# A language-model tower on one core: rolled loops written out, the order of the steps on each engine laid out anew, two loads issued earlier

**Profiler page.** The page is one execution under the profiler, slowest core; times in us unless marked ns, Lnnn a source line. Parts: engine busy times, 40 slices in busy tenths (PEclk is TensorE's granted clock), DMA queues, the critical chain, the costliest instruction groups (busy, mean ns, idle before and its releaser), DMA issues.

```text
span 440.7 us, 14461 instructions
## 1 busy us (share of the span) xinstructions
PE 381.9 (87%) x4208; PEld 281.3 (64%) x4208; DVE 371.4 (84%) x1558; ACT 320.0 (73%) x803; POOL 310.1 (70%) x530
## 2 busy tenths in 40 slices
PE   0237899999999999999999998916789999999996
PEld 0115567777676777677776776615667777777764
DVE  5386589999999999999999988983358999999895
ACT  1134599998898899889888888714358888888763
POOL 5366448777877877787778766675677888888541
PEclk9999999999999999999999999965559999999999
DMA  1733323000000000000000000000000100000111
GB/s 38 232 100 103 109 80 77 29 1 0 0 0 0 0 0 0 0 0 0 0 0 1 1 1 3 2 0 1 0 1 2 25 12 24 12 24 13 27 25 37
DMA packets 13790, 10.80 MB, mean 24 GB/s; under 512 B 9345, under 2 KB 11585, under 8 KB 13633
## 3 DMA queue, kind: packets, MB, share of 16 engines
q1 hardware_dynamic: 13760, 10.45, 8.6%
HBM read 8.33 MB, written 2.11 MB: 24 GB/s over the span
## 4 chain that ended last, share of the span: by engine, by line
PE 40%; DVE 30%; issue 12%; ACT 6%; POOL 6%; DMA 2%; DVEq 1%; ACTq 1%; POOLq 0%; SPq 0%
PE ps_t L753 5%; ACT x L438 4%; PE ps_t L760 4%; DVE hTl L1102 4%; PE ps_x L820 4%; PE ps_dn L706 3%; DVE prod L1113 3%; PE ps_t L596 3%; DVE H L999 2%; PE ps_t L746 2%; DMA W<-weights 2%; PE ps_up L678 2%; PE ps_up L679 2%; PE ps_dn L805 2%; DVE bn_moe L942 2%
## 5 line engine op out<-in xcount | busy, mean ns | idle before, releaser
L489 ACT ACTIVATE hT<-ps_up,W 128x512 f32<-128x512 f32 x128 | 87.1, 682 | 12.0 <-PE ps_up L679 8.9
L378 POOL TENSOR_TENSOR H<-H,prod 128x256 f32 (+1 forms) x64 | 52.0, 813 | 32.4 <-DVE prod L1113 28.6
L706 PEld LDWEIGHTS ps_dn<-W,hT 128*128 128x128 f32 x512 | 67.4, 192 | 5.6
L706 PE MATMUL ps_dn<-W,hT 128*128 128x64 f32 x512 | 64.1, 268 | 0.0
L380 POOL TENSOR_TENSOR H<-H,prod 128x256 f32 (+1 forms) x64 | 48.6, 760 | 8.3 <-POOL H L378 3.5
L678 PE MATMUL ps_up<-XS,w_hi 128*128 (+1 forms) x128 | 49.7, 388 | 0.0
L679 PE MATMUL ps_up<-XS,w_lo 128*128 (+1 forms) x128 | 49.3, 385 | 0.0
L1113 DVE TENSOR_TENSOR prod<-ps_dn,CW 128x512 f32<-128x512 f32 x64 | 44.0, 688 | 2.3 <-POOL H L380 0.7
L1102 DVE TENSOR_TENSOR hTl<-hT,hTh 128x512 f16<-128x512 f32 x64 | 44.7, 700 | 0.0
L495 ACT ACTIVATE hTh<-hT 128x512 f16<-128x512 f32 x64 | 40.0, 625 | 0.3
L438 ACT ACTIVATE x<-H,nmr_att,rstd_att 128x64 f32 (+1 forms) x64 | 23.0, 429 | 17.6 <-POOL nmr_att L370 8.8
(11 more groups left out here) (226 smaller groups left out, 1334.3 us busy)
## 6 DMA issues: line engine op xcount, KB each, us to landing
tok_b<-tok SPq DMA_DIRECT2D x16, 256.0 KB, 3.0
pos_b<-pos_scratch SPq DMA_DIRECT2D x16, 128.0 KB, 3.2
out<-H SPq DMA_DIRECT2D x16, 128.0 KB, 2.0
W<-weights SPq DMA_DIRECT2D x1, 1740.0 KB, 8.7
W<-weights SPq DMA_DIRECT2D x1, 161.0 KB, 2.2
tok_i<-tok SPq DMA_DIRECT2D x1, 32.0 KB, 2.1
tok_ci<-tok_cols SPq DMA_DIRECT2D x1, 32.0 KB, 2.0
emb_last<-emb_tail SPq DMA_DIRECT2D x1, 24.0 KB, 2.0
```

The costliest lines, as they stand in the source:

```text
L378: pool.tensor_tensor(Hg3(m), Hg3(m), prod[:, k, :, 0, :], ALU.add).then_inc(sum_a, 1)
L489: act.activation(hT[:, e % 4, :], ps_up[e % 2][:, :], ACT.Gelu, bias=w("b1")[:, e:e + 1], scale=1.0 / WS).then_inc(gelu_rdy, 1)
L706: last = pe.matmul(ps_dn[p % 2][:, c:c + D], hid[:, s * T:(s + 1) * T], wgt, start=False, stop=True, skip_group_check=True)
```

**Starting point.**

| what | value |
|---|---|
| time, median of 3 runs | 443.03 us (441.75 to 443.18) |
| the profiled execution's own time | 442.56 us |
| its span in the profile | 440.7 us |
| TensorE (PE) busy | 381.9 us, 87% |
| VectorE (DVE) busy | 371.4 us, 84% |
| ScalarE (ACT) busy | 320.0 us, 73% |
| GpSimd (POOL) busy | 310.1 us, 70% |
| chain that ended last | PE 40%, DVE 30%, issue 12%, ACT 6%, POOL 6%, DMA 2% |
| granted TensorE clock | full, except 5 to 6 tenths from about 290 to 330 us |

**Task.**

```python
pos  = (length - t * mask) * mask                  # per token; length = tokens that are not 0
pe   = emb_table[pos]                              # [64, 128, 64]
pe   = pe / max(sqrt(sum(pe * pe, axis=1)), 1e-12)
rel  = equal(tok_i, tok_j) * lower_triangle * mask_i * mask_j
h    = einsum('bji,bjh->bih', rel / rel.sum(-2), pe @ W_in.T) + b_oah

# tanh RNN: h_new = tanh(x W_ih' + h W_hh' + b); it steps over the first axis (64 steps, 128 columns)
h   += rnn(layernorm(h))
# mixture of 8 experts: softmax gate, the best two experts of each token
h   += sum_e cw[:, e] * (gelu(x @ W1[e] + b1[e]) @ W2[e] + b2[e])      # x = layernorm(h)
# attention with x as queries, keys and values, inside each sequence
h   += softmax(x @ x.T / 8) @ x                                       # x = layernorm(h)
# router: one of 32 small experts for each token
h   += relu(relu(x @ F1[i] + f1[i]) @ F2[i] + f2[i])                   # i = argmax(x @ R + r)
```

**Modification.**

`run` writes out all rounds instead of rolling the middle ones, and SyncE's two loops are written out as well. SyncE issues the token rows of group 0 and the late weights (1740 KB) before it waits for the positions; the position rows still follow the position store. In all eight step lists the steps stand in a new order, with some lags changed. In the back half TensorE's round now begins with the steps of the routed experts and ends with `context`, and all its lags are smaller by one or two. GpSimd's longest lag in the back half is 6 instead of 10. No step is added or taken away. The diff below leaves out the lists of GpSimd's front, of ScalarE, of TensorE's front and of VectorE's back, which are reordered in the same manner.

```diff
--- before.py
+++ after.py
@@ -250,14 +250,10 @@
 
 
 
-            for i in range(top + 1):
+            for i in range(NG + top):
                 round_(i)
                 if i < len(between) and between[i]:
                     between[i]()
-            with eng.Fori(top + 1, NG) as i:
-                round_(i)
-            for i in range(NG, NG + top):
-                round_(i)
 
         def step(work, g, *args):
@@ -277,25 +273,31 @@
             sp.dma_start(W[:, 0:early], weights[:, 0:early]).then_inc(w_ld, 16)
             sp.dma_start(emb_last[:, :], emb_tail).then_inc(w_ld, 16)
 
+            tok_flat = tok.rearrange("b t -> (b t)")
+
+            def load_tokens(g):
+                sp.dma_start(tok_b[:, bass.ts(g, GT)], tok_flat[bass.ts(g, GT)].partition_broadcast(P)).then_inc(grp_ld, 16)
+
+            load_tokens(0)
+            sp.dma_start(W[:, early:], weights[:, early:]).then_inc(w_late, 16)
+
             sp.wait_ge(pos_steps, 8)
             sp.dma_start(pos_dram, pos_h[:, :]).then_inc(pos_st, 16)
             sp.wait_ge(pos_st, 16)
-            tok_flat = tok.rearrange("b t -> (b t)")
             pos_flat = pos_dram.rearrange("b t -> (b t)")
 
-            def load_group(g):
-                sp.dma_start(tok_b[:, bass.ts(g, GT)], tok_flat[bass.ts(g, GT)].partition_broadcast(P)).then_inc(grp_ld, 16)
+            def load_positions(g):
                 sp.dma_start(pos_b[:, bass.ts(g, GT)], pos_flat[bass.ts(g, GT)].partition_broadcast(P)).then_inc(grp_ld, 16)
 
-            load_group(0)
-            sp.dma_start(W[:, early:], weights[:, early:]).then_inc(w_late, 16)
-            with sp.Fori(1, NG) as g:
+            load_positions(0)
+            for g in range(1, NG):
 
                 sp.wait_ge(grp_ld, g * 32)
-                load_group(g)
+                load_tokens(g)
+                load_positions(g)
 
             out_v = out.rearrange("b t d -> t b d")
-            with sp.Fori(0, NG) as g:
+            for g in range(NG):
                 sp.wait_ge(fin_rdy, g + 1)
                 sp.dma_start(out_v[:, bass.ts(g, GS), :], Hg3(g)).then_inc(out_st, 16)
             sp.wait_ge(out_st, 16 * NG)
...
@@ -420,13 +422,13 @@
                 pool.tensor_tensor(Hg(f), Hg(f), y[:, :], ALU.add).then_inc(fin_rdy, 1)
 
             def back(i):
-                step(rstd_of, i - 4, "att", x3_rdy)
-                step(rstd_of, i - 6, "ffn", x4_rdy)
-                step(normalise_ffn, i - 6)
-                step(finish, i - 10)
-                step(add_context, i - 5)
-
-            run(pool, back, 10)
+                step(add_context, i - 2)
+                step(rstd_of, i, "att", x3_rdy)
+                step(rstd_of, i - 2, "ffn", x4_rdy)
+                step(normalise_ffn, i - 2)
+                step(finish, i - 6)
+
+            run(pool, back, 6)
 
         @block.scalar
         def _(act):
...
@@ -823,22 +825,22 @@
                 last.then_inc(f2_mm, 1)
 
             def back(i):
-                step(scores, i - 2)
-                step(first, i - 6, 3)
-                step(turn_route, i - 5)
-                step(router, i - 4)
-                step(context, i - 2)
-                step(second, i - 6, 0)
-                step(first, i - 5, 0)
-                step(second, i - 6, 1)
-                step(second, i - 6, 2)
-                step(first, i - 5, 1)
-                step(turn_x3, i - 1)
-                step(second, i - 6, 3)
-                step(first, i - 5, 2)
-                step(turn_x4, i - 3)
-
-            run(pe, back, 6)
+                step(first, i - 5, 3)
+                step(second, i - 5, 0)
+                step(first, i - 4, 0)
+                step(second, i - 5, 1)
+                step(turn_x3, i)
+                step(first, i - 4, 1)
+                step(second, i - 5, 2)
+                step(turn_x4, i - 2)
+                step(scores, i)
+                step(second, i - 5, 3)
+                step(first, i - 4, 2)
+                step(router, i - 2)
+                step(turn_route, i - 3)
+                step(context, i)
+
+            run(pe, back, 5)
 
         @block.vector
         def _(dve):
@@ -1116,51 +1118,51 @@
 
             def front(i):
                 step(top2, i - 5, 11)
+                step(softmax8, i - 5, 5)
+                step(top2, i - 5, 12)
+                step(hidden_low, i - 5, 1)
                 step(hn_low, i - 2)
                 step(weigh, i - 6, 3)
-                step(top2, i - 5, 12)
-                step(degree, i - 2)
-                step(softmax8, i - 5, 5)
-                step(inverse_degree, i - 2)
-                step(high_half, i - 4, x2, x2_parts, x2_rdy, xsT_mm, hi2_rdy)
                 step(softmax8, i - 5, 6)
                 step(softmax8, i - 5, 7)
+                step(degree, i - 2)
+                step(inverse_degree, i - 2)
                 step(embedded, i - 2)
+                step(high_half, i - 4, x2, x2_parts, x2_rdy, xsT_mm, hi2_rdy)
                 step(softmax8, i - 5, 8)
                 step(low_half, i - 4, x2, x2_parts, hi2_rdy, x2p_rdy)
                 step(weigh, i - 5, 0)
-                step(hidden_low, i - 5, 3)
                 step(stats_in, i - 2, "rnn", h1_rdy)
                 step(stats_out, i - 2, "rnn")
-                step(one_hot, i)
                 step(top2, i - 4, 0)
                 step(top2, i - 4, 1)
-                step(hidden_low, i - 5, 5)
                 step(top2, i - 4, 2)
                 step(top2, i - 4, 3)
+                step(hidden_low, i - 5, 3)
+                step(top2, i - 4, 4)
+                step(equal_tokens, i - 1, 0)
+                step(hidden_low, i - 5, 5)
+                step(equal_tokens, i - 1, 1)
+                step(equal_tokens, i - 1, 2)
+                step(top2, i - 4, 5)
                 step(weigh, i - 5, 1)
-                step(equal_tokens, i - 1, 0)
-                step(top2, i - 4, 4)
-                step(weigh, i - 5, 2)
+                step(top2, i - 4, 6)
                 step(add_states, i - 3)
+                step(one_hot, i)
                 step(softmax8, i - 4, 0)
                 step(stats_in, i - 3, "moe", h2_rdy)
-                step(top2, i - 4, 5)
-                step(stats_out, i - 3, "moe")
-                step(top2, i - 4, 6)
-                step(hidden_low, i - 5, 7)
                 step(softmax8, i - 4, 1)
                 step(top2, i - 4, 7)
+                step(weigh, i - 5, 2)
+                step(stats_out, i - 3, "moe")
+                step(hidden_low, i - 5, 7)
+                step(top2, i - 4, 8)
+                step(equal_tokens, i - 1, 3)
                 step(softmax8, i - 4, 2)
-                step(top2, i - 4, 8)
-                step(equal_tokens, i - 1, 1)
+                step(top2, i - 4, 9)
                 step(softmax8, i - 4, 3)
-                step(top2, i - 4, 9)
-                step(equal_tokens, i - 1, 2)
-                step(hidden_low, i - 4, 1)
+                step(top2, i - 4, 10)
                 step(softmax8, i - 4, 4)
-                step(top2, i - 4, 10)
-                step(equal_tokens, i - 1, 3)
 
             run(dve, front, 6, (prepare_up, None, prepare_down))
...
```

More of the change, by code:

```diff
@@ L393, in front @@
             def front(i):
+                step(expert_sum, i - 5, 1)
+                step(rstd_of, i - 3, "moe", x2_rdy)
+                step(expert_sum, i - 5, 2)
+                step(expert_sum, i - 5, 3)
                 step(expert_sum, i - 4, 0)
                 step(rstd_of, i - 1, "rnn", x1_rdy)
-                step(expert_sum, i - 4, 1)
                 step(scale_w_in, i)
[L398 to L402, removed]
+            run(pool, front, 5, (prepare_router, prepare_first))
             def add_context(a):
@@ L497, in front @@
             def front(i):
+                step(hidden_high, i - 4, 3)
+                step(gelu, i - 4, 4)
+                step(tanh, i - 2, 2)
                 step(xs_out, i - 3)
-                step(tanh, i - 2, 2)
+                step(gelu, i - 4, 5)
+                step(pe_squares, i)
+                step(tanh, i - 2, 3)
+                step(hidden_high, i - 4, 5)
+                step(logit_tanh, i - 3)
                 step(gelu, i - 4, 6)
-                step(pe_squares, i)
+                step(normalise, i - 1, "rnn", x1, x1T_mm, x1_rdy)
                 step(gelu, i - 4, 7)
-                step(tanh, i - 2, 3)
+                step(pe_out, i)
                 step(hidden_high, i - 4, 7)
-                step(logit_tanh, i - 3)
                 step(gelu, i - 3, 0)
-                step(normalise, i - 1, "rnn", x1, x1T_mm, x1_rdy)
+                step(x1T_out, i - 1)
                 step(gelu, i - 3, 1)
-                step(pe_out, i)
                 step(hidden_high, i - 3, 1)
+                step(hn_out, i)
                 step(gelu, i - 3, 2)
-                step(x1T_out, i - 1)
-                step(hn_out, i)
-                step(gelu, i - 3, 3)
```

(58 more changed lines are left out.)

**Predicted.** TensorE and VectorE were taken as nearly full in the front half, TensorE as full in the back half. The terms summed as 443.0 - 2.3 - 2.5 + 0.5 = 438.7 us, with a range of 431.5 to 444.0 us.

**Outcome.** The edit cost 2.3% of the run time.

The changed kernel takes 452.73 us (median of 4 runs, 451.04 to 453.08), the kernel before in the same measurement 442.39 us. The ratio is 1.0226 with a 95% interval of 1.0192 to 1.0260: slower by some 10 us. The profiled execution took 453.08 us, its span is 451.4 us against 440.7 us.

A forecast was written before the change was run, and what follows sets the result against it.

The forecast's parts named there:

- the one-hot compare: Front half, VectorE's nine rolled rounds: written out it falls from 602 to 350 ns, 0.25 us a round, gaining 2.3 us.
- VectorE's idle time: Front half: the new order takes back half of VectorE's 0.55 us of idling a round, gaining 2.5 us over nine rounds.
- The start: Kernel start: position rows come 2 us later behind 1740 KB in flight, of which about 0.5 us is left as loss.
- The back half: Back half: TensorE is busy for all of a 7.3 us round and its work stays, so nothing is won; filling and draining cost the same.
- The strongest way to slower: Position rows 3.5 us late, TensorE waiting 0.2 us in 16 back rounds, only the one-hot's gain against: 447 us; slower 0.15.

**Why the prediction was wrong.**

The forecast was 438.7 us, faster by 4.3 us, and the kernel became slower by 10 us, to 452.73 us. **The cause is the new order of the steps in the front half's four lists.** With these lists put back and all else of the change kept, the kernel took 442.9 us, as before the change. Of the forecast's terms the two gains, for the one-hot compare and for VectorE's idle time, failed, and a term for TensorE's clock was missing. The loss has two parts.

- **TensorE's clock, about 6.9 us of the 10.7 us of span in the profiled executions.** In the changed kernel TensorE stays at its lower level (1.2 GHz) until about 70 us, before until about 58 us, and falls to it once more for 7 us at the end of the front half. Eight filler matmuls (2.9 us) in a spot where TensorE waits for 0.7 us anyway brought the upper level from 57 us on; the span fell from 451.4 to 444.5 us, although nothing useful was added. In time that is 446.3, 446.3, 450.7 and 454.5 us in four runs against 451.0 to 453.1 us, so the size is less sure than the direction. The Trainium skill's page "TensorE: Matmul & The Clock Gate", section "What's actually happening", says that the lower level is the default and that activity releases it; the filler run agrees. But activity alone does not tell the moment: by the profile TensorE was busy for all of 60 to 70 us in the changed kernel, and stayed at the lower level. 3.4 us of the 6.9 us were there by the fifth group, and that part is shown: with no filler, but two steps moved on GpSimd, the upper level also came early, by 59.5 us, and the stretch from VectorE's fourth `hn_lo` (the low half of the projected embedding) to the fifth fell from 20.8 to 16.2 us (16.4 us with the fillers). Most of the rest came at the end of the front half, where the clock no longer fell. What makes it fall there is not shown: TensorE was as little busy there in the filler run (2.78 of 5 us against 3.02), and the mean granted clock differs between runs of one kernel. With the front lists put back two of ten runs showed 0.942 and 0.945 instead of 0.953 to 0.954 and took 447.6 and 446.4 us.
- **A longer full round, about 3.4 us.** A round takes 15.43 us instead of 15.10 us, over some eleven rounds (the lag grows from 5.0 us at the fifth group to 8.4 us at the last). No single step of it was found. With GpSimd's deviation for the RNN moved ahead of an expert sum, TensorE's 0.5 us wait for `x1` (the normalised input of the RNN) turned into one for the scaled projection weights (15.57 us); with these moved ahead too it turned into one for VectorE's `hn_lo` (15.52 us). That the order makes the round is shown, by 15.16 us with the lists put back; which part of it does is open.

Point by point:

- *The one-hot compare (the embedding lookup's 128x512 operand) was to gain 2.3 us: 602 ns in the rolled rounds, 350 ns written out.* This step failed. The times were right, the cause was not: with the lists of before, all rounds written out, it takes 696 ns. It is long where it starts during an add of GpSimd: 0.70 us in that kernel at 188.79 us, in an add from 188.61 us on that lasts 0.73 us; 0.76 us in the kernel before at 81.67 us, in a round that was written out already, in an add from 81.56 us on. The latter could have been read in advance. It is short where no add runs beside it. The new order freed it, 342 ns, and `x_parts` (412 to 938 ns) and `cand` (178 to 718 ns) grew instead; both now start during an add of GpSimd (176.41 us in one from 176.30 us on, 186.50 us in one from 186.07 us on). The page "SBUF — State Buffer" of the Trainium skill, section "SBUF: two separate sides", says that GpSimd and certain VectorE operations (in a two-port mode, or with two inputs in SBUF against a GpSimd operation that reads SBUF) share a pair of ports under an exclusive lock, which the one that starts first keeps for its whole instruction. That the one-hot at 188.79 us ends 0.15 us after the add fits it, as far as GpSimd's spans, which are rough, can show; no run here isolates it.
- *The new order was to take back half of VectorE's 0.55 us of idling a round, another 2.5 us.* This step failed as well. The wait for ScalarE's `x` that it named did vanish from VectorE, but VectorE idled for 0.91 of 13 us instead of 0.48, and the round grew by 0.33 us. The forecast looked at one engine's idle time only, and the reordered lists put other waits on the loop through all four engines: ScalarE waits up to 1.4 us a round for GpSimd, TensorE 0.5 us for ScalarE.
- *The start was to lose 0.5 us by the later position rows.* Near, and in part by luck. The position rows came 1.1 us later, where 2 us were forecast, and `hn_lo` started 0.2 us earlier instead of later; with the front lists put back and the new loads kept it started 1.0 us later than before, so the loss was real and the new order hid it.
- *The back half was to cost what it did.* Right: the changed kernel is 11.1 us behind at its first step and 10.8 us at its last.
- *What was missing.* TensorE's clock, up to 6.9 us, has no term in the forecast. The kernel before ran its first wide matmuls at the lower level until 58 us, and this could be read from their spacing; the chance that another order holds it longer was not weighed.
- *The strongest way to slower* was put at 447 us, with position rows 3.5 us late and waits in the back half. The rows came 1.1 us late and the back half kept its time; the loss came from the half in which the gain was expected.

**What to carry to other kernels.**

Before an order of steps is changed, read at which moments TensorE's clock steps up or down in the trace of before, from the spacing of equal matmuls where the clock column does not tell; a few microseconds of filler work in a spot where TensorE waits is a cheap test of what the clock costs. An operation that is slower in one place than in another with the same shapes should be held against what the neighbouring engine does at that moment before the difference is put down to the loop form; rounds of the other form in the same trace are a free test. Where two engines are over nine tenths full and the other two at about nine and eight tenths, a list is not judged by one engine's idle time; the two moves of single steps that were tried here only moved the wait.

**What the runs showed of the hardware that was not expected.**

- The moment of the clock's rise hangs on small shifts. With TensorE's list and work unchanged, moving two steps on GpSimd brought the upper level by 59.5 us instead of about 70 us, and the granted clock then fell again twice before 100 us (one profiled execution of each kernel). What decides it is not settled here.
- A 16 KB store issued 4 us behind loads of 256 and 1740 KB on the same queue took 5.3 us to land, against 1.7 us with these loads not yet issued.
- Writing out about ten rounds of every list, together with the earlier loads and the new order of the back half, cost and gained nothing that can be measured (442.9 against 442.15 us; not tried alone), though the instructions loaded over the two instruction queues grew from 0.35 to 0.78 MB between the kernel before and the changed one.
